# Inverse deviations of six layer norms by powers on GpSimd in the place of ScalarE roots, in a two-layer attention and expert kernel

### What is the reference?

```python
x = L0_attn_x                                   # 8 sequences of 256 tokens, width 128
x = _layernorm(x + _L0_attn_ref(x, ...))       # its own first step normalises x (norm 0); this is norm 1
x = _layernorm(x + _L0_ffn_ref(x, ...))        # norm 2
x = _layernorm(x + _L1_attn_ref(x, ...))       # its own first step normalises x once more (norm 3); this is norm 4
x = _layernorm(x + _L1_ffn_ref(x, ...))        # norm 5

def _layernorm(x, axis=-1, eps=1e-05):
    m = jnp.mean(x, axis=axis, keepdims=True)
    v = jnp.var(x, axis=axis, keepdims=True)
    return (x - m) / jnp.sqrt(v + eps)

# _L0_attn_ref: causal linear attention
xn = (x - mu) * jax.lax.rsqrt(var + LN_EPS) * ln_g + ln_b
q, k, v = jnp.split(xn @ w_qkv + b_qkv, 3, axis=-1)
gate = jax.nn.sigmoid(xn @ w_gate + b_gate)
k = k * gate
q = jax.nn.elu(q) + 1.0
k = jax.nn.elu(k) + 1.0
attn = jnp.einsum('btd,bsd->bts', q, k) * mask
out_num = jnp.einsum('bts,bsd->btd', attn, v)
out_den = jnp.sum(q * jnp.cumsum(k, axis=1), axis=-1, keepdims=True) + DEN_EPS
return out_num / out_den @ w_proj + b_proj

# _L0_ffn_ref: 8 experts of 128x128, the best 2 of each token, weights renormalised

# _L1_attn_ref: 16 heads of width 8, weights from distances
Xn = (X - mu) / jnp.sqrt(var + LN_EPS)
Q, K, V, G = jnp.split(..., 4, axis=-1)        # of Xn @ W_in.T + b_in
sq = q2 + jnp.swapaxes(k2, -1, -2) - 2.0 * jnp.einsum('bhqd,bhkd->bhqk', Q, K)
dist = jnp.sqrt(jnp.maximum(sq, 0.0))
W = (SHEP_EPS + dist) ** (-2)
W = W / (SHEP_EPS + jnp.sum(W, axis=-1, keepdims=True))
return X + (G * (W @ V)) @ W_out.T + b_out

# _L1_ffn_ref: 8 experts of hidden width 352, the best 2 of each token
h = jax.nn.silu(jnp.einsum('td,ehd->teh', xt, W1)) * jnp.einsum('td,ehd->teh', xt, W3)
out = jnp.einsum('teh,edh->ted', h, W2)
```

### Which lines change?

All inverse deviations are computed by GpSimd: it adds the constant to the variance and raises the sum to the power -0.5, in two instructions of one or two columns. The roots of ScalarE, VectorE's reciprocals behind them and five table loads of ScalarE go (one of them is put ahead, at the start). Norm 1 is taken of the attention's result before its division: VectorE multiplies the residual by the denominator in the place of dividing, and the constant under the root is multiplied by the denominator's square, which ScalarE computes. The query features are computed ahead of the key features, and the gate's product is done in two halves of 128 tokens, each when its half is ready. The products that start the contexts are issued earlier. In the distance attention the bias of queries and keys is no longer added by two products of TensorE, but by each instruction that reads the PSUM bank, and its 1-row load goes. Norm 3, which is folded into norm 2, gets its scale when the turned tile is copied. In norm 4 ScalarE normalises the second tile beside VectorE. Some counts of filling products change.

```diff
+RSTD3_SCALE = (1 + LN_EPS) ** -0.5
...
-        BUSY = [12, 6, 2, 4, 2, 14, 4, 2, 16, 12, 16, 6, 9, 3, 2]
+        BUSY = [12, 6, 2, 4, 2, 14, 8, 2, 16, 12, 16, 5, 9, 2, 2]
...
+            pool.memset(minus_half[:], -0.5).then_inc(s["half"], 1)
+            pool.wait_ge(s["half"], 1)
+
+            def inverse_deviation(n, out, variance, guarded, constant, sem, count):
+
+                if n == 1:
+                    pool.tensor_tensor(guarded, variance, constant, ALU.add).then_inc(s[sem], 1)
+                else:
+                    pool.tensor_scalar(guarded, variance, constant, None, ALU.add).then_inc(s[sem], 1)
+                pool.wait_ge(s[sem], count)
+                return pool.tensor_tensor(out, guarded, minus_half[:, 0:out.shape[1]], ALU.pow)
...
+            pool.wait_ge(s["stats0"], TILES + 1)
+            inverse_deviation(0, ln[0][3][:], ln[0][1][:, :, 1], ln[0][2][:], LN_EPS, "guarded0", 1).then_inc(s["rstd0"], 1)
...
                 pool.tensor_tensor(xb[:, t, :], x[:, t, :], row["b_proj"], ALU.add).then_inc(s["xb"], 1)
+            for t in range(TILES):
+                pool.wait_ge(s["den"], t + 1)
+                pool.wait_ge(s["stats1"], 2 * t + 2)
+                inverse_deviation(1, ln[1][3][:, t:t + 1], ln[1][1][:, t, 1:2], ln[1][2][:, t:t + 1], den_eps[:, t:t + 1],
+                                  "guarded1", t + 1).then_inc(s["rstd1"], 1)
...
+            pool.wait_ge(s["stats2"], 2 * TILES)
+            inverse_deviation(3, rstd3[:], ln[2][1][:, :, 1], std3[:], LN_EPS * LN_EPS / (1 + LN_EPS), "guarded3", 1).then_inc(s["rstd3"], 1)
+            inverse_deviation(2, ln[2][3][:], ln[2][1][:, :, 1], ln[2][2][:], LN_EPS, "guarded2", 1).then_inc(s["rstd2"], 1)
...
+            pool.wait_ge(s["stats4"], TILES + 1)
+            inverse_deviation(4, ln[4][3][:], ln[4][1][:, :, 1], ln[4][2][:], LN_EPS, "guarded4", 1).then_inc(s["rstd4"], 1)
...
+            pool.wait_ge(s["stats5"], TILES + 1)
+            inverse_deviation(5, ln[5][3][:], ln[5][1][:, :, 1], ln[5][2][:], LN_EPS, "guarded5", 1).then_inc(s["rstd5"], 1)
...
-            act.preload_act_table_set("sqrt_and_others")
+            act.preload_act_table_set("exp_and_others")
             act.wait_ge(s["consts"], 2)
             act.wait_ge(s["in_x"], 16)
             nc.scalar.activation(diag_k[:], ident, ACT.Copy, scale=col(B_K)).then_inc(s["diag_k"], 1)
-            deviations(0, "stats0", "std0")
-            act.preload_act_table_set("exp_and_others")
             act.wait_ge(s["half_bias"], 1)
             act.wait_ge(s["gate_p"], 1)
             nc.scalar.activation(th[:], gate_bank[:, 0:SEQ], ACT.Tanh, scale=0.5, bias=half_bias[:]).then_inc(s["th"], 1)
-            act.wait_ge(s["kg"], 1)
-            nc.scalar.activation(k_exp[:], kg[:], ACT.Exp, scale=0.5).then_inc(s["k_exp"], 1)
             act.wait_ge(s["q_p"], 1)
             nc.scalar.activation(q_exp[:], q_bank[:, 0:SEQ], ACT.Exp, bias=col(B_Q)).then_inc(s["q_exp"], 1)
             nc.scalar.activation(qr[:], q_bank[:, 0:SEQ], ACT.Relu, bias=col(B_Q)).then_inc(s["qr"], 1)
+            act.wait_ge(s["kg"], 1)
+            nc.scalar.activation(k_exp[:], kg[:], ACT.Exp, scale=0.5).then_inc(s["k_exp"], 1)
...
-            act.preload_act_table_set("sqrt_and_others")
-            for t in range(TILES):
-                act.wait_ge(s["stats1"], 2 * t + 2)
-                nc.scalar.activation(ln[1][2][:, t:t + 1], ln[1][1][:, t, 1:2], ACT.Sqrt, bias=col(EPS)).then_inc(s["std1"], 1)
+            for t in range(TILES):
+                act.wait_ge(s["r1"], t + 1)
+                nc.scalar.activation(den_eps[:, t:t + 1], ctx_banks[t][:, D:D + 1], ACT.Square, scale=LN_EPS ** 0.5).then_inc(s["den"], 1)
             act.wait_ge(s["x1T_p"], 1)
             nc.scalar.activation(x1T[:, 0:P], turned[0][:, 0:P], ACT.Copy).then_inc(s["x1T"], 1)
-            act.preload_act_table_set("exp_and_others")
...
-            act.wait_ge(s["stats2"], 2 * TILES)
-            nc.scalar.activation(std3[:], ln[2][1][:, :, 1], ACT.Sqrt, scale=1.0 + LN_EPS, bias=col(EPS_SQUARED)
-                                 ).then_inc(s["std3"], 1)
-            nc.scalar.activation(ln[2][2][:], ln[2][1][:, :, 1], ACT.Sqrt, bias=col(EPS)).then_inc(s["std2"], 1)
             act.wait_ge(s["x2T_p"], 1)
-            nc.scalar.activation(x2T[:, 0, :], x2T_banks[0][:, 0:P], ACT.Copy).then_inc(s["x2T"], 1)
+            nc.scalar.activation(x2T[:, 0, :], x2T_banks[0][:, 0:P], ACT.Copy, scale=RSTD3_SCALE).then_inc(s["x2T"], 1)
...
-            nc.scalar.activation(sq[:, 0, :], qk_banks[0][:, 0:SEQ], ACT.Square).then_inc(s["squares"], 1)
+            nc.scalar.activation(sq[:, 0, :], qk_banks[0][:, 0:SEQ], ACT.Square, bias=col(B_Q2)).then_inc(s["squares"], 1)
             act.wait_ge(s["k2_p"], 1)
-            nc.scalar.activation(sq[:, 1, :], qk_banks[1][:, 0:SEQ], ACT.Square).then_inc(s["squares"], 1)
-            nc.scalar.activation(lanes_high[:, 1, :], qk_banks[1][:, 0:SEQ], ACT.Copy).then_inc(s["keys_high"], 1)
+            nc.scalar.activation(sq[:, 1, :], qk_banks[1][:, 0:SEQ], ACT.Square, bias=col(B_K2)).then_inc(s["squares"], 1)
+            nc.scalar.activation(lanes_high[:, 1, :], qk_banks[1][:, 0:SEQ], ACT.Identity, bias=col(B_K2)).then_inc(s["keys_high"], 1)
...
-            act.preload_act_table_set("sqrt_and_others")
             act.wait_ge(s["oT_p"], 1)
             nc.scalar.activation(oT[:, 0:P], oT_banks[0][:, 0:P], ACT.Copy).then_inc(s["oT"], 1)
-            act.wait_ge(s["stats4"], TILES + 1)
-            nc.scalar.activation(ln[4][2][:], ln[4][1][:, :, 1], ACT.Sqrt, bias=col(EPS)).then_inc(s["std4"], 1)
             act.preload_act_table_set("silu_and_others")
-
-
+            act.wait_ge(s["offset4"], 1)
+            nc.scalar.activation(x3[:, 1, :], r3[1], ACT.Identity, scale=ln[4][3][:, 1:2], bias=offset4[:]).then_inc(s["x3_act"], 1)
...
-            act.preload_act_table_set("sqrt_and_others")
-            act.wait_ge(s["stats5"], TILES + 1)
-            nc.scalar.activation(ln[5][2][:], ln[5][1][:, :, 1], ACT.Sqrt, bias=col(EPS)).then_inc(s["std5"], 1)
...
+            dve.wait_ge(s["q_exp"], 1)
+            dve.wait_ge(s["qr"], 1)
+            nc.vector.scalar_tensor_tensor(q_feat[:], q_exp[:], 1.0, qr[:], ALU.min, ALU.add).then_inc(s["feats"], 1)
             dve.wait_ge(s["k_exp"], 1)
             dve.wait_ge(s["kr"], 1)
             nc.vector.scalar_tensor_tensor(k_feat[:], k_exp[:], 1.0, kr[:], ALU.min, ALU.add).then_inc(s["feats"], 1)
-            dve.wait_ge(s["q_exp"], 1)
-            dve.wait_ge(s["qr"], 1)
-            nc.vector.scalar_tensor_tensor(q_feat[:], q_exp[:], 1.0, qr[:], ALU.min, ALU.add).then_inc(s["feats"], 1)
...
-                nc.vector.reciprocal(rden[:, t:t + 1], ctx_banks[t][:, D:D + 1]).then_inc(s["den"], 1)
-                dve.wait_ge(s["den"], t + 1)
                 dve.wait_ge(s["xb"], t + 1)
-                nc.vector.scalar_tensor_tensor(r1[:, t, :], ctx_banks[t][:, 0:D], rden[:, t:t + 1], xb[:, t, :],
+                nc.vector.scalar_tensor_tensor(r1[:, t, :], xb[:, t, :], ctx_banks[t][:, D:D + 1], ctx_banks[t][:, 0:D],
                                                ALU.mult, ALU.add).then_inc(s["r1"], 1)
                 dve.wait_ge(s["r1"], t + 1)
                 statistics_and_moments(1, r1[:, t, :], t, s["stats1"])
             for t in range(TILES):
-                dve.wait_ge(s["std1"], t + 1)
-                nc.vector.reciprocal(ln[1][3][:, t:t + 1], ln[1][2][:, t:t + 1]).then_inc(s["rstd1"], 1)
                 dve.wait_ge(s["rstd1"], t + 1)
...
-            dve.wait_ge(s["std3"], 1)
-            nc.vector.reciprocal(rstd3[:], std3[:]).then_inc(s["rstd3"], 1)
-            dve.wait_ge(s["std2"], 1)
-            nc.vector.reciprocal(ln[2][3][:], ln[2][2][:]).then_inc(s["rstd2"], 1)
             dve.wait_ge(s["rstd3"], 1)
             for t in range(TILES):
                 normalise(xc, r2[:, t, :], 2, t, rstd3).then_inc(s["xc"], 1)
             dve.wait_ge(s["x2T_p"], 2)
-            nc.vector.tensor_copy(x2T[:, 1, :], x2T_banks[1][:, 0:P]).then_inc(s["x2T_dve"], 1)
+            nc.vector.tensor_scalar(x2T[:, 1, :], x2T_banks[1][:, 0:P], RSTD3_SCALE, None, ALU.mult).then_inc(s["x2T_dve"], 1)
...
-            nc.vector.tensor_copy(lanes_high[:, 0, :], qk_banks[0][:, 0:SEQ]).then_inc(s["lanes_high"], 1)
+            nc.vector.tensor_scalar(lanes_high[:, 0, :], qk_banks[0][:, 0:SEQ], col(B_Q2), None, ALU.add).then_inc(s["lanes_high"], 1)
             for side in range(2):
                 dve.wait_ge(s["keys_high" if side else "lanes_high"], 1)
-                nc.vector.tensor_tensor(lanes_low[:, side, :], qk_banks[side][:, 0:SEQ], lanes_high[:, side, :].bitcast(F32),
-                                        ALU.subtract).then_inc(s["lanes_low"], 1)
+                nc.vector.scalar_tensor_tensor(lanes_low[:, side, :], qk_banks[side][:, 0:SEQ], col(B_K2 if side else B_Q2),
```

(74 more changed lines are left out.)

### What did one profiled run look like?

How to read it: one execution, slowest core, us unless ns; L and a number is a source line. 1 busy time by engine, 2 the same in 40 slices (tenths; PEclk the granted TensorE clock), 3 DMA queues, 4 the chain that set the end, 5 groups by cost and what they waited for, 6 DMA issues and landing times.

```text
span 91.6 us, 1631 instructions; the slowest of 8 cores (89.7 to 91.6 us)
## 1 busy us (share of the span) xinstructions
PE 79.1 (86%) x582; PEld 61.3 (67%) x582; DVE 61.2 (67%) x181; ACT 52.3 (57%) x85; POOL 42.6 (47%) x53
## 2 busy tenths in 40 slices
PE   5859999999798876998799876899999999999910
PEld 3426885567475644676575334579999999999900
DVE  2375476897633899998694654759784746476771
ACT  5355555775541899999999971633333333333620
POOL 7400304060089929999926980007599992000000
PEclk9999999999858996558999999999999999999995
DMA  1779999999400000000000000000000000000002
GB/s 37 155 220 273 299 372 314 350 339 370 168 16 0 4 0 0 0 7 0 0 0 0 0 0 0 0 7 4 0 0 0 0 7 4 0 0 0 0 0 57
DMA packets 2248, 6.88 MB, mean 75 GB/s; under 512 B 382, under 2 KB 1023, under 8 KB 2112
## 3 DMA queue, kind: packets, MB, share of 16 engines
q1 hardware_dynamic: 2096, 6.71, 23.1%
q10 hardware_dynamic: 144, 0.07, 0.3%
HBM read 6.65 MB, written 0.13 MB: 74 GB/s over the span
## 4 chain that ended last, share of the span: by engine, by line
PE 51%; ACT 27%; DVE 14%; DMA 3%; issue 3%; DVEq 0%; ACTq 0%
PE bank L1063 10%; ACT sb_w L466 7%; ACT sb_w L483 7%; PE bank L1026 6%; PE bank L1027 5%; PE bank L1028 5%; ACT sb_w L488 5%; PE bank L868 4%; DMA sb_first<-first 3%; DVE sb_stats L524 3%; PE bank L802 2%; PE bank L886 2%; PE bank L904 2%; ACT L491 1%; PE bank L966 1%
## 5 line engine op out<-in xcount | busy, mean ns | idle before, releaser
L799 PE MATMUL bank<-sb_idle_high 128*128 128x256 bf16 x120 | 18.4, 311 | 2.3 <-DVE sb_idle_high L533 1.1
L513 ACT ACTIVATE sb_silu<-bank 128x256 f32<-128x256 f32 x22 | 8.4, 384 | 17.5 <-PE bank L1028 16.2
L799 PEld LDWEIGHTS bank<-sb_idle_high 128*128 128x128 bf16 x120 | 12.9, 112 | 6.7 <-ACT sb_w L483 1.5
L370 POOL TENSOR_TENSOR sb_gu_low<-sb_gu_raw,sb_gu_high 128x512 fp32r<-128x512 f32 x11 | 14.1, 1277 | 0.8
L1026 PE MATMUL bank<-sb_x_high,sb_gu_high 128*128 128x256 f32 x42 | 13.4, 319 | 0.0
L1063 PE MATMUL bank<-sb_down_raw,sb_h 128*128 128x128 f32 (+1 forms) x88 | 13.2, 274 | 0.0
L773 DVE TENSOR_TENSOR sb_h<-bank,sb_silu 128x256 f32<-128x256 f32 (+2 forms) x23 | 9.3, 407 | 4.6 <-ACT sb_silu L513 4.6
L1028 PE MATMUL bank<-sb_x_high,sb_gu_low 128*128 128x256 f32 x42 | 11.7, 279 | 0.0
L1027 PE MATMUL bank<-sb_x_low,sb_gu_high 128*128 128x256 f32 x42 | 11.7, 279 | 0.0
L1063 PEld LDWEIGHTS bank<-sb_down_raw,sb_h 128*128 128x128 f32 (+1 forms) x88 | 11.6, 190 | 0.0
L1026 PEld LDWEIGHTS bank<-sb_x_high,sb_gu_high 128*128 128x128 f32 x42 | 8.0, 190 | 0.0
(11 more groups left out here) (211 smaller groups left out, 152.0 us busy)
## 6 DMA issues: line engine op xcount, KB each, us to landing
sb_gu_raw<-w_gu SPq DMA_DIRECT2D x3, 768.0 KB, 11.9
sb_down_raw<-w_down SPq DMA_DIRECT2D x1, 1536.0 KB, 18.6
sb_w_exp<-w_exp SPq DMA_DIRECT2D x1, 512.0 KB, 7.5
sb_gu_raw<-w_gu SPq DMA_DIRECT2D x1, 512.0 KB, 14.9
sb_front<-front SPq DMA_DIRECT2D x1, 384.0 KB, 8.3
sb_rows<-rows SPq DMA_DIRECT2D x1, 264.0 KB, 5.0
sb_sel_norms_raw<-sel_norms SPq DMA_DIRECT2D x1, 260.0 KB
sb_sel_lanes_raw<-sel_lanes SPq DMA_DIRECT2D x1, 256.0 KB, 8.3
```

Source lines behind the costliest of these rows:

```text
L370: pool.tensor_tensor(gu_low[:, lanes], gu_raw[:, lanes], gu_high[:, lanes].bitcast(F32), ALU.subtract).then_inc(s["w_low"], 1)
L513: nc.scalar.activation(silu[u % RING][:], gu_banks[u % 4][:, 0:SEQ], ACT.Silu).then_inc(s["silu"], 1)
L799: mm(bank[at][:, 0:SEQ], idle_high[:, 0:P], idle_high[:], start=True, stop=True)
```

### How fast was the old version?

| what | value |
|---|---|
| time, median of 3 (lowest to highest) | 93.26 us (93.17 to 94.17) |
| the profiled execution's own time | 93.31 us |
| its span on the slowest core (all cores) | 91.6 us (89.7 to 91.6) |
| PE busy | 79.1 us (86%) |
| DVE busy | 61.2 us (67%) |
| ACT busy | 52.3 us (57%) |
| POOL busy | 42.6 us (47%) |
| chain that ended last | PE 51%; ACT 27%; DVE 14%; DMA 3%; issue 3% |

### Faster or slower?

The kernel now needs 2.1% more time.

The change made the kernel slower: 95.77 us median of 4 runs (95.36 to 97.87) against 93.65 us for the kernel before, a ratio of 1.0213 with a 95% interval of 1.0146 to 1.0281.

A forecast was written before the change was run, and what follows sets the result against it. Serial chains of small operations hopping between engines set the end around ScalarE's exponential stage; the gated network between is TensorE-bound, untouched. 0.96 us added, 0.75 us gained, net 0.2 us longer: 93.4 us, range 92.2 to 94.6.

The forecast's parts named there:

- Price of an inversion: Norms 0, 2, 4 and 5: addition, power and hops about 0.9 us; 0.28 us dearer in norms 0 and 5; 0.96 us added altogether.
- Norm 4: Norm 4: shared normalisation and a table load no longer delaying the copy leave about 0.2 us of added time.
- Queries ahead of keys: Ahead of the attention scores: with query features first, VectorE runs through and the scores start about 0.4 us earlier.
- the hidden power: Norm 1: first tile's power hides behind second tile's statistics, giving back 0.06 us; two reciprocals go, 0.2 us each.
- Bias by the readers: Distance attention: the bias products were called off the path, so no time was counted for them.
- The strongest opposite case: Powers on GpSimd: a large fixed part, 0.5 us or more each time, gives 95 us; slower by over 1%: chance 0.23.

### Why was the prediction wrong?

The prediction said 93.4 us, inside the noise of before; measured were 95.77 us, 2.1% slower than before (93.65 us in the same set of runs). **The main cause of the outcome is the power chain on GpSimd. With all powers of the changed kernel replaced by root and reciprocal (the table loads come back with them, and norm 4 is not shared; the rest of the change stays), the cores without a loss of rate fell from 91.5 to 91.7 us to 89.0 to 89.6 us, and from the first statistics to the result from 85.99 to 83.50 us, 2.5 us; against 84.06 us of the kernel before, the rest of the change is a gain of about 0.6 us.**

- **Price of an inversion: the step that failed.** It said 0.9 us from the moments to the subtraction, 0.28 us dearer than root and reciprocal. The trace of the changed kernel has 1.22 us against 0.64 us, 0.58 us dearer (last norm: 89.75 to 90.97 us, against 88.33 to 88.97 us). The power of two columns was sized at 0.53 us, by giving it an addition's fixed part (0.19 us) and dividing the rest of a 16-column power (2.93 us) by its columns. It took 0.72 us, as its own fixed part is 0.40 us: one column takes 0.56 us, and sixteen take 2.91 us. That is 0.2 us per norm. The other 0.1 us is in the addition (0.22 us for 0.19) and the three hops (0.27 us together, to GpSimd, between its two instructions and back to VectorE, where about 0.2 us was allowed). The way that it replaces was counted from the root's start, 0.60 us, and is 0.64 us from the end of the moments, which takes a little back. Over norms 0, 2, 4 and 5 the sum was 2.36 us where 0.96 us was forecast: 1.4 us, nearly all of the miss.
- **Norm 4: failed too.** It said that sharing the normalisation with ScalarE and losing a table load from the path would leave 0.2 us of the price. Measured were 0.56 us, part of the 2.36 us above. With powers in the kernel before, which does not share, it was 0.59 us: the sharing is worth 0.03 us. The second tile's normalisation waits for an offset first (0.21 us on VectorE) and takes 0.46 us on ScalarE. And the table load was not on the path: in the kernel before it does hold ScalarE's copy of the first turned tile, but VectorE's copy of the second ends later (58.22 us for 58.08 us on core 3).

```profile
56.50 1.28 ACT L503 ACT_TABLE_LOAD   x1
57.80 0.28 ACT L507 ACTIVATE sb_x3T<-bank 128x128 f32<-128x128 f32 x1
```

```profile
57.93 0.29 DVE L734 COPY sb_x3T<-bank 128x128 f32<-128x128 f32 x1 [0.42 <-PE bank L802]
```

- **Queries ahead of keys: right in kind, gained more.** 0.4 us were forecast; from the normalised x to the first masked scores it is 5.21 us for 5.86 us, 0.65 us less, also with the powers taken out. The gate's product in two halves lies in the same stretch and was not run apart. It lets ScalarE's tanh start 0.26 us sooner after the normalised x (2.14 us for 2.40), but the key product times the gate, which VectorE computes next, starts only 0.04 us sooner (2.95 us for 2.99).
- **Norm 1: the hidden power was not hidden.** Two reciprocals went, 0.2 us each, as said. But 0.32 us, not 0.06 us, were given back, since only the first tile's power hides behind statistics: the second tile's waits for it and then takes its own time on the path (moments to tile 1.01 for 0.69 us). The net is 0.1 us of the forecast 0.34 us.
- **Bias by the readers.** It was called off the path. The square that reads the bank with the bias takes 0.48 us for 0.38 us, and the way from norm 2 to the first slots is 0.1 us longer (5.13 for 5.04). The fillers added there are not the reason: with them and the old bias products it is 5.05 us.
- **What was not seen: TensorE's rate.** The prediction counted durations only. In 12 of 24 core spans the first products of the changed kernel ran at half rate, which cost each such core 1.5 to 2 us; the kernel before has that as well (one core of its profiled execution, at 11.87 us to the first masked scores where others are at 10.2 to 10.8), so it is not new. Five filling products in the waits of norm 0 took it away in 79 of 80 spans and brought the median from 95.77 to 94.55 us, still 1.5% above before. Around norm 2 the change's added fillers hold a clock that otherwise falls to 0.50 of full, the level of 1.2 GHz. With the old counts of fillers there the changed kernel was 3.5% above before in the place of 2.1%, and its cores without the half-rate stage took 92.6 to 93.1 us in the place of 91.6 us. The powers alone, put into the kernel before, took 99.26 us without these fillers and 95.71 us with them. So the change made up for a part of its own harm, and of a loss that six of eight cores of the kernel before already had around norm 2. On the slowest core this does not show: it was 1.4 to 2.9 us above the least disturbed core before, and is 2.1 to 2.3 us above it now. The Trainium skill (TensorE: Matmul & The Clock Gate, Part 1) says that the same kernel can show different counts of slow products from run to run, by where the activity monitor stands when the kernel starts; here the number of cores varies too, as the same program had three such cores in one execution and six in another; why a given core has the loss no run here shows.
- **The strongest opposite case** was named as a large fixed part in the power, 0.5 us or more, giving 95 us. The direction and nearly the size came so, but not by these figures: the fixed part was 0.40 us, and the price of a norm 0.58 us instead of 0.28 us, with norm 1 and norm 4 missed beside it.

In sum, on cores without a loss of rate: 2.36 us for four norms, minus 0.65 us, minus 0.08 us in norm 1, plus 0.1 us of bias reading are 1.7 us. The second experts add 0.25 us, as the units there start 1.17 us apart for 1.15 us at a granted clock of 1.00; that holds with the powers taken out as well, and its cause is open. Together it is 1.9 us, 2.1% of 93.65 us.

### What carries over to other kernels?

Size a tiny instruction from a tiny one: a 16-column power (2.91 us) less an addition's fixed part, divided by its columns, hides the power's own fixed part, and a chain of add and power on GpSimd (1.22 us here) does not replace a root and a reciprocal (0.64 us) on a path where every hop counts, even if it saves five table loads. When a serial stretch gets longer, look at what TensorE does in the meantime, on every core: the slowest of eight sets the time, and five filling products lowered the median by 1.2 us. Judge each part alone: reordering, undivided norm and fillers were gains here, and the powers ate them.

### What did the runs show of the hardware?

- A power on GpSimd costs about 0.40 us plus 0.16 us per column of 128 rows (0.558, 0.722 and 2.912 us for 1, 2 and 16 columns). The addition of two columns took 0.221 us, where VectorE's instructions of the same kind and shape take 0.15 to 0.16 us (`TENSOR_SCALAR` 128x2, 21.66 us on the slowest core). The Trainium skill (GPSIMD Engine Reference, 3.1 Elementwise — side-by-side cycle accounting) counts two software dispatch hops for an instruction of GpSimd where VectorE has one; the dearer small addition is in line with it, though no run here shows what it is spent on.
- A per-partition bias on a read of PSUM is not free: ScalarE's square of 128x256 went from 0.38 to 0.48 us. The Trainium skill (ScalarE: Activation LUTs, What ACT_TABLE_LOAD costs) gives about 93 ns for each such operand, and the trace agrees.

```profile
26.29 0.38 ACT L448 ACTIVATE sb_sq<-bank 128x256 f32<-128x256 f32 x1 [1.22 <-PE bank L904]
```

```profile
27.41 0.48 ACT L462 ACTIVATE sb_sq<-bank,sb_first 128x256 f32<-128x256 f32 x1 [0.51 <-PE bank L900]
```

The first line is of the kernel before, the second of the changed one, both from the timeline of the slowest core.
- Products ran at half rate for some 4 us while the records' granted clock was 1.00; in the early part of a program the spacing of the products has to be looked at.
